# Routed experts: the gate of a row travels with the row it is gathered with

**Profiler page.** One profiled execution on the slowest core, in us unless ns is written; L12 is line 12 of the kernel. 1 busy time (PEld: TensorE's weight loads), 2 busy tenths in 40 slices (PEclk: granted clock), 3 DMA queues, 4 the chain that ended last, 5 costly groups with the idle time before them and its releaser, 6 DMA issues. The chain is left out here.

```text
span 1792.3 us, 35803 instructions; the slowest of 8 cores (1767.9 to 1792.3 us)
## 1 busy us (share of the span) xinstructions
PE 1283.7 (72%) x11964; PEld 1007.1 (56%) x11964; DVE 1182.4 (66%) x4178; ACT 839.6 (47%) x2478; POOL 797.6 (45%) x1188
## 2 busy tenths in 40 slices
PE   6777774776776774976445999648956768876868
PEld 4656653555554563973224776548844656655646
DVE  3568777999973986677995677656739544423432
ACT  3445554777753431553233788435611155222532
POOL 2789987666663743633432455526361010011000
PEclk9999996889867985998775999759967888877879
DMA  3000002330005001230023000142411210021000
GB/s 98 2 2 2 2 5 51 79 78 8 8 4 134 1 1 66 54 52 22 13 56 95 25 3 3 49 85 80 65 52 17 77 49 4 25 43 75 1 1 7
DMA packets 72565, 66.88 MB, mean 37 GB/s; under 512 B 15432, under 2 KB 65728, under 8 KB 71904
## 3 DMA queue, kind: packets, MB, share of 16 engines
q1 hardware_dynamic: 66784, 51.86, 10.9%
q0 software_dynamic: 5168, 11.87, 3.5%
q10 hardware_dynamic: 432, 0.86, 0.2%
HBM read 52.77 MB, written 11.80 MB: 36 GB/s over the span
## 5 line engine op out<-in xcount | busy, mean ns | idle before, releaser
L1768 DVE TENSOR_REDUCE L0self_mpad<-L0self_bank 128x8 f32<-128x1024 f32 x64 | 75.3, 1219 | 57.1 <-PE L0self_bank L1597 57.1
L3788 DVE MATCH_REPLACE8 topk_W<-topk_m,topk_W 128x120 f32<-128x120 f32 x384 | 98.5, 270 | 0.0
L3782 DVE MAX8 topk_m<-topk_W 128x8 f32<-128x120 f32 x384 | 79.8, 272 | 0.0
L1292 ACT ACTIVATE L1x_PT<-L1x_bank,L1x_rn 120x1024 f32<-120x1024 f32 x64 | 71.1, 1111 | 14.7 <-PE L1x_bank L1198 14.7
L1698 ACT ACTIVATE L0self_PT<-L0self_bank 128x1024 f32<-128x1024 f32 x64 | 62.1, 1021 | 33.7 <-PE L0self_bank L1610 33.7
L3652 PE MATMUL topk_bank<-topk_diag,topk_P 128*120 128x128 f32 x256 | 43.6, 324 | 32.3 <-issue 27.5
L1597 PE MATMUL L0self_bank<-L0self_B,L0self_A 32*128 32x256 f32 x512 | 38.6, 415 | 38.7 <-ACT L0self_PT L1698 38.7
L3609 POOL TENSOR_TENSOR topk_P<-topk_ex,topk_left 128x480 f32<-128x480 f32 x32 | 38.4, 1200 | 55.0 <-ACT topk_left L3712 55.0
L2464 POOL DMA_INDIRECT L1ffn_xb<-L1ffn_rows,L1ffn_source x39 | 40.8, 1045 | 41.4 <-DMA L1ffn_xb<-L1ffn_rows,L1ffn_source 23.6
L2464 POOL DMA_INDIRECT L0ffn_xb<-L0ffn_rows,L0ffn_source x39 | 40.3, 1032 | 42.1 <-DVE L0ffn_source L2747 13.0
L3652 PEld LDWEIGHTS topk_bank<-topk_diag,topk_P 128*120 128x120 f32 x256 | 37.1, 219 | 37.8 <-issue 37.5
(11 more groups left out here) (883 smaller groups left out, 4648.2 us busy)
## 6 DMA issues: line engine op xcount, KB each, us to landing
toeplitz<-s4d_kernel SPq DMA_DIRECT2D x8, 1024.0 KB
L3experts_table<-in_L_experts SPq DMA_DIRECT2D x8, 514.5 KB, 11.0
soft_table<-in_L_experts SPq DMA_DIRECT2D x8, 514.0 KB, 9.6
L0ffn_W<-in_L_experts_w SPq DMA_DIRECT2D x1, 4096.0 KB
L1ffn_W<-in_L_experts_w SPq DMA_DIRECT2D x1, 4096.0 KB
L0ffn_finished<-L0ffn_z SPq DMA_DIRECT2D x9, 256.0 KB
L1ffn_finished<-L1ffn_z SPq DMA_DIRECT2D x9, 256.0 KB
L0ffn_rows<-X SPq DMA_DIRECT2D x1, 2048.0 KB, 7.3
```

Source lines behind the costliest of these rows:

```text
L1292: act.activation(PTs[n % 2][:, own], scores[:, own, :].rearrange("k j (c t) -> k j c t", t=T), ACT.Exp, scale=rn[n % 2][0:K, 1:2]).then_in ...
L1768: dve.tensor_reduce(mpad[n % 2][:, own, 0:4], scores[:, own, :].rearrange("t j (c k) -> t j c k", k=T), AX.X, ALU.max).then_inc(max_ready, 1)
L3782: dve.max(m8[n % 2][:, q, h, :], W[n % 2][:, h, :] if q else scores[:, h, :]).then_inc(R.sorted_, 1)
L3788: dve.match_replace(W[n % 2][:, h, :], m8[n % 2][:, q, h, :], W[n % 2][:, h, :] if q else scores[:, h, :], TAKEN).then_inc(R.taken, 1)
```

**Old kernel.**

| | us |
|---|---|
| median of 3 runs | 1791.18 (1790.39 to 1811.89) |
| profiled execution, its own time | 1794.0 |
| its span, slowest core (core 5) | 1792.3 |
| spans of the 8 cores | 1767.9 to 1792.3 |
| stage L0ffn, first to last instruction | 678.5 to 800.4 |
| L0ffn: gates ready / indices ready / first gather | 685.8 / 700.6 / 700.9 |
| L0ffn: store of X, issue to landing | 678.5, 7.3 |
| L0ffn: GpSimd's table copies | 679.73 to 681.39 |
| L0ffn: products for the gates (VectorE) / gate matmuls (TensorE) / first addition | 705.59 to 709.8 / 712.90 to 714.95 / 715.37 |
| stage L1ffn begins | 1152.3 |
| L1ffn: gates ready / indices ready / last store of rows landed | 1176.3 / 1192.8 / 1182.9 |
| L1ffn: first gather issued / its transpose | 1193.1 / 1199.8 |
| L1ffn: first output ready / first addition / block 3 begins | 1208.6 / 1212.8 / 1214.3 |

**Computes.**

```python
# layer 0
logits = (x @ w_red) @ normalized(wg).T
gates = softmax(logits); idx = argmax(gates); score = gates[idx]
h = gelu(x @ w1[idx] + b1[idx]); y = h @ w2[idx] + b2[idx]
x = layernorm(x + y * score)
# layer 1
probs = softmax(x @ Wr + br); gates = max(probs); idx = argmax(probs)
xn = layernorm(x) * ln_g + ln_b
h = relu(xn @ W1[idx] + b1[idx]); y = h @ W2[idx] + b2[idx]
x = layernorm(x + y * gates)
```

**Patch.** X gets a 129th column. VectorE writes the gates there, the store takes X with the gates as rows of 129 values, and the gathered block brings the gate of each row along. The parts, products, matmuls and the reduction for the gates go away. The store of X now waits for the gates; in L1ffn it comes after half of the normalized rows. In L0ffn the three table copies are on ScalarE, after the exponentials; in L1ffn they stay on GpSimd.

```diff
@@ -157,7 +157,8 @@
         def sb(name, shape, dtype=F32):
             return stack.enter_context(nc.sbuf_tensor(name, shape, dtype))
 
-        self.X = sb("X", [T, B, D])
+        self.rows_of_X = sb("X", [T, B, D + 1])
+        self.X, self.gates = self.rows_of_X[:, :, 0:D], self.rows_of_X[:, :, D]
         self.ident = sb("ident", [128, 128])
         self.anti = sb("anti", [128, 128])
         self.identb = sb("identb", [128, 128], BF16)
@@ -2351,8 +2352,8 @@
     XS = 16
     XL = 3
     WL = 3
-    XO = 0 if first else D
-    RW = XO + D
+    XN = 0 if first else D + 1
+    RW = XN + D + (1 if first else 0)
     ROUND = 1.5 * 2.0 ** 23
     rows = nc.dram_tensor(f"{name}_rows", (T * B, RW), F32, kind="Internal").ap()
     finished = nc.dram_tensor(f"{name}_finished", (BLOCKS * 128, D), F32, kind="Internal").ap()
@@ -2380,15 +2381,13 @@
         ve1, rs1, shift1 = s.sb("ve1", [T, B]), s.sb("rs1", [T, B]), s.sb("shift1", [T, B])
         xn = s.sb("xn", [T, B, D])
     lg, eq = s.sb("lg", [T, B, E]), s.sb("eq", [T, B, E])
-    mx, sm, prob, least = s.sb("mx", [T, B]), s.sb("sm", [T, B]), s.sb("prob", [T, B]), s.sb("least", [T, B])
+    mx, sm, least = s.sb("mx", [T, B]), s.sb("sm", [T, B]), s.sb("least", [T, B])
     one, total = s.sb("one", [T, E, B]), s.sb("total", [T, E, B])
     incl, start, at_ = s.sb("incl", [T, E, B]), s.sb("start", [T, E, B]), s.sb("at", [T, E, B])
     ends, begins, shift = s.sb("ends", [T, E]), s.sb("begins", [T, E]), s.sb("shift", [T, E])
     pos, blk = s.sb("pos", [T, B]), s.sb("blk", [T, B])
     blk_b, lane_b = s.sb("blk_b", [T, B], BF16), s.sb("lane_b", [T, B], BF16)
     numbers_b = s.sb("numbers_b", [T, BLOCKS], BF16)
-    parts, rest, marked_p = s.sb("parts", [T, 3, B], BF16), s.sb("rest", [T, B]), s.sb("marked_p", [T, B, 3, BLOCKS], BF16)
-    share = s.sb("share", [128, BLOCKS])
     lanes_b, batch_b = s.sb("lanes_b", [T, 128], BF16), s.sb("batch_b", [T, B, BLOCKS], BF16)
     in_lane, in_block = s.sb("in_lane", [T, B, 128], BF16), s.sb("in_block", [T, B, BLOCKS], BF16)
     marked = s.sb("marked", [T, B, 2, BLOCKS], BF16)
@@ -2413,7 +2412,7 @@
     names = ("turned xT_by_act "
              "logits_psum logits_read step mean_var var_eps1 rstd1 mean_scaled shift1_ready xn_ready "
              "exps_in exps_ready one_ready sums_psum sums_read prob_ready in_block_ready in_lane_ready "
-             "bounds_in bounds_psum hot_ready b1_psum b1_ready offsets_ready index_psum source_ready split edges_set tables_ready parts_in parts_ready rest_ready marked_ready share_psum share_ready "
+             "bounds_in bounds_psum hot_ready b1_psum b1_ready offsets_ready index_psum source_ready split edges_set tables_ready "
              "rows_stored w_ready xb_psum xbT_ready h_psum h_ready y_psum z_ready stats_ready moments_ready var_eps rstd normed")
     R = type("Ready", (), {n: s.sem(n) for n in names.split()})
     x_in = [s.sem(f"x_in{k}") for k in range(XS)]
@@ -2426,12 +2425,18 @@
         @block.sync
         def _(sp):
             stored = rows.rearrange("(t b) d -> t b d", t=T)
-            sp.dma_start(stored[:, :, XO:XO + D], X[:]).then_inc(R.rows_stored, 16)
             if not first:
-                for g in range(GROUPS):
+                for g in range(GROUPS // 2):
                     side = slice(g * GR, (g + 1) * GR)
                     sp.wait_ge(R.xn_ready, (g + 1) * GR)
-                    sp.dma_start(stored[:, side, 0:D], xn[:, side, :]).then_inc(R.rows_stored, 16)
+                    sp.dma_start(stored[:, side, XN:XN + D], xn[:, side, :]).then_inc(R.rows_stored, 16)
+            sp.wait_ge(R.prob_ready, 1)
+            sp.dma_start(stored[:, :, 0:D + 1], core.rows_of_X[:]).then_inc(R.rows_stored, 16)
+            if not first:
+                for g in range(GROUPS // 2, GROUPS):
+                    side = slice(g * GR, (g + 1) * GR)
+                    sp.wait_ge(R.xn_ready, (g + 1) * GR)
+                    sp.dma_start(stored[:, side, XN:XN + D], xn[:, side, :]).then_inc(R.rows_stored, 16)
             core.load_following(sp)
             for g in range(NGROUPS):
                 k = norm_group(g)
@@ -2443,10 +2448,10 @@
             pool.memset(edges[:], 0.0).then_inc(R.edges_set, 1)
             pool.memset(b2_parts[:], 0.0).then_inc(R.edges_set, 1)
             given.wait(pool)
-            pool.tensor_copy(lanes_b[:], lanes_of[:]).then_inc(R.tables_ready, 1)
-            pool.tensor_copy(batch_b[:], batch_of[:]).then_inc(R.tables_ready, 1)
-            pool.tensor_copy(numbers_b[:], numbers[:, :, 0]).then_inc(R.tables_ready, 1)
             if not first:
+                pool.tensor_copy(lanes_b[:], lanes_of[:]).then_inc(R.tables_ready, 1)
+                pool.tensor_copy(batch_b[:], batch_of[:]).then_inc(R.tables_ready, 1)
+                pool.tensor_copy(numbers_b[:], numbers[:, :, 0]).then_inc(R.tables_ready, 1)
                 for half in range(2):
                     side = slice(half * B // 2, (half + 1) * B // 2)
                     pool.wait_ge(R.var_eps1, half + 1)
@@ -2469,15 +2474,6 @@
                 pool.tensor_tensor(rs[:, k[0]:k[-1] + 1], ve[:, k[0]:k[-1] + 1], core.neghalf[:, 0:len(k)], ALU.pow).then_inc(R.rstd, 1)
 
             pool.wait_ge(R.rows_stored, 16 * (1 if first else 1 + GROUPS))
-            pool.wait_ge(R.prob_ready, 1)
-            for part in range(3):
-                of = prob if part == 0 else rest
-                if part:
-                    pool.wait_ge(R.rest_ready, part)
-                pool.tensor_copy(parts[:, part, :], of[:]).then_inc(R.parts_ready, 1)
-                if part < 2:
-                    pool.wait_ge(R.parts_ready, part + 1)
-                    pool.tensor_tensor(rest[:], of[:], parts[:, part, :], ALU.subtract).then_inc(R.rest_ready, 1)
             pool.wait_ge(R.source_ready, 1)
             for k in range(LEAD):
                 gather(k)
@@ -2536,18 +2532,12 @@
                 last = pe.matmul(logits[:, f * BLOCKS:(f + 1) * BLOCKS], b1[:, f * 128:(f + 1) * 128], hot[0:E, :], start=True, stop=True)
             last.then_inc(R.b1_psum, 1)
 
-            def shares():
-                pe.wait_ge(R.marked_ready, 3)
-                for b in range(B):
-                    last = pe.matmul(sums[:, 0:3 * BLOCKS], in_lane[:, b, :], marked_p[:, b, :, :].rearrange("t a k -> t (a k)"), start=b == 0, stop=b == B - 1)
-                last.then_inc(R.share_psum, 1)
-
             def turn_block(k):
                 pe.wait_ge(x_in[k % XS], 16 * (k // XS + 1))
                 if k >= 2:
 
                     pe.wait_ge(R.xbT_ready, k - 1)
-                pe.transpose(tp[k % 2][:, 0:128], xb[:, k, 0:D], core.ident[:]).then_inc(R.xb_psum, 1)
+                pe.transpose(tp[k % 2][:, 0:128], xb[:, k, XN:XN + D], core.ident[:]).then_inc(R.xb_psum, 1)
 
             def up(k):
                 pe.wait_ge(R.w_ready, k + 1)
@@ -2580,8 +2570,6 @@
                 if k + 1 < BLOCKS:
                     up(k + 1)
                 down(k)
-                if k == 1:
-                    shares()
 
         @block.scalar
         def _(act):
@@ -2600,7 +2588,12 @@
                     normed_rows(g - GROUPS // 2)
             act.wait_ge(R.exps_in, 1)
             act.activation(eq[:], eq[:], ACT.Exp).then_inc(R.exps_ready, 1)
-            if not first:
+            if first:
+                given.wait(act)
+                act.activation(numbers_b[:], numbers[:, :, 0], ACT.Copy).then_inc(R.tables_ready, 1)
+                act.activation(lanes_b[:], lanes_of[:], ACT.Copy).then_inc(R.tables_ready, 1)
+                act.activation(batch_b[:], batch_of[:], ACT.Copy).then_inc(R.tables_ready, 1)
+            else:
                 act.wait_ge(R.shift1_ready, 2)
                 for g in range(GROUPS // 2, GROUPS):
                     normed_rows(g)
@@ -2700,7 +2693,7 @@
 
             dve.wait_ge(R.exps_ready, 1)
             link(dve.tensor_reduce(sm[:], eq[:], AX.X, ALU.add))
-            dve.reciprocal(prob[:], sm[:]).then_inc(R.prob_ready, 1)
+            dve.reciprocal(core.gates, sm[:]).then_inc(R.prob_ready, 1)
             dve.wait_ge(R.sums_psum, 1)
             before = sums[:, 0:E * B].rearrange("t (e b) -> t e b", e=E)
             link(dve.tensor_copy(total[:].rearrange("t e b -> t (e b)"), sums[:, E * B:2 * E * B]))
@@ -2760,20 +2753,13 @@
             dve.wait_ge(R.offsets_ready, 1)
             for k in range(WL):
                 expert_weights(k)
-            dve.wait_ge(R.parts_ready, 3)
-            for part in range(3):
-                dve.tensor_tensor(marked_p[:, :, part, :], in_block[:], parts[:, part, :].unsqueeze(2).to_broadcast([T, B, BLOCKS]),
-                                  ALU.mult).then_inc(R.marked_ready, 1)
             dve.tensor_copy(core.place[:], pos[:]).then_inc(R.step, 1)
             links[0] += 1
             dve.wait_ge(R.step, links[0])
-            dve.wait_ge(R.share_psum, 1)
```

(4 more changed lines are left out.)

**Predicted.** The prediction took TensorE to bound the 39-block loop in both routed stages. About 5 us gained in L0ffn plus 1 us in L1ffn made 6 us, 1791.2 to 1785 us, range 1779 to 1791.

**After the run.** Slower: a run takes 1.3% more time than it did.

The changed kernel took 1.0126 times the time of the kernel before (95% interval 1.0102 to 1.0151): about 22.6 us more on the 1791 us before, some 1814 us, where 1785 (1779 to 1791) were forecast. Its profiled execution has a span of 1812.9 us on core 3; the view of the cores shows the two dies apart.

What follows compares the result with a forecast made beforehand.

Steps and rivals of the forecast that it cites:

- by those rates 3 MB land near 1189 to 1192, just in time: L1ffn: X, started at 1176.3, and 1 MB of normalized rows land before the gathers could start at 1192.8.
- the 2 to 3 us counted for the next stage's loads: L1ffn: the next stage's loads are pushed into the first gathers, 2 to 3 us lost, so 1 us gained.
- The slower outcome that the prediction weighed: L1ffn: 516-byte pieces at half rate, stores landing near 1200, gathers 7 us late, 1795 us; no chance of its own.
- 3.5 us gained: L0ffn: without the gate matmuls block 3 can begin near 713.3 on TensorE, which had waited until 716.84.
- what the loop's start gains should last to its end: Both routed stages: TensorE bounds the 39-block loop, two microseconds a block, so a gain at its start is kept.
- The 3.6 us counted for L1ffn: L1ffn: the same wait for the gate matmuls as in L0ffn, worth 3.6 us there.
- the indices of L0ffn came 1.4 us earlier, as forecast: L0ffn: table copies on ScalarE speed up the multiply at line 2695, some 1.4 us off a serial chain.
- The store of X in L0ffn: L0ffn: the store starts near 686, takes 7.3 us and lands near 694, before the indices at 700.6.

**Why the prediction was wrong.**

**The main cause.** In the second routed stage (L1ffn) each row of the DRAM buffer is 129 values of X and 128 normalized values, a pitch of 1028 bytes, so that its pieces start and end at addresses that are no longer multiples of 64 bytes. The store of X then moved 89 to 96 GB/s in place of 288 with the DMA engines just as full: 98 ns a packet of 516 bytes against 29 ns for 512. Its data took 22.4 us, not 8, the normalized rows queued behind it, and the first gather was issued 62.2 us after the stage's start in place of 40.8. The stage took 167.1 us against 144.2: of the 22.9 us, 19.0 were there at the first addition of an expert's output. Two kernels take the parts apart. The old layout with the new, late order took 145.8 us for the stage and 0.9997 of the time before; the new layout stored at the old, early moment took 158.4 us and 1.0050. The changed kernel with rows padded to whole lines of 64 bytes brought the stage to 149.5 us, with the store of X at 36 ns a packet. With this stage alone put back as before it took 143.4 us and the whole 1.0028 of the time before, an interval that holds no change. The slow part is in DRAM: 512-byte pieces at the odd positions slowed as well, and X stored out of 516-byte rows in SBUF to the old positions took 28 ns a packet. Nor is a single odd piece slow: 512 of them stored with nothing else in the queue took 27 to 35 ns in the mean on each core. The cost showed when thousands were stored in a row, by all eight cores in the same stage; whether one core alone would see it no run shows.

**The step that failed: "by those rates 3 MB land near 1189 to 1192, just in time".** The prediction expected the late store of X and the 1 MB of normalized rows behind it to land before the indices were ready. It read the rate from stores of 512-byte pieces at a pitch of 1024 and carried it over to another layout; the stores held the gathers back until 21.7 us after the indices. The lateness was seen, and it is harmless at the old rate: by itself it cost 1.6 us, near the 2 to 3 us counted for the next stage's loads. The slower outcome that the prediction weighed named the right place, slow 516-byte pieces, but at half the rate; it was about a third, and the normalized rows, still 512 bytes each, slowed as well (104 ns with the early store). The gathers came 21.4 us late, where that outcome had 7.

The Trainium skill ("DMA: Bandwidth & Descriptors", Specifications) gives 512 bytes as the least transfer for the full line rate, with read-modify-write below it. By that rule alone the pieces of 516 bytes would have been fast; the trace has them more than three times slower, and the measurement decides. The Trainium skill ("Collectives: The Full Stack", the rules for kernel authors) aligns buffers to 32 bytes to keep the hardware from read-modify-write. What was measured fits it, whole lines of 64 bytes at 36 ns and odd positions at 98 ns, though the first odd pieces of a burst went at 27 to 35 ns; no run here tells 32 bytes from 64, or shows the mechanism itself.

**The step on the first routed stage: "3.5 us gained" by the missing gate matmuls, "what the loop's start gains should last to its end".** The head start was there: the first addition came 6.2 us earlier (39.0 to 32.8 us after the stage's start), 1.4 of it from the earlier indices. It didn't last. The second addition, whose output had been waiting in the kernel before, followed after 3.1 us and not 1.7, and at the 6th addition 3.6 us were left, at the 9th 2.9, at the last 2.3. TensorE bounds the middle of the loop, but VectorE meets the first normalization after seven more blocks, and GpSimd, which issues 20 gathers first, has not made the roots yet. With the normalization four blocks later, on the kernel with whole lines, L0ffn fell from 120.2 to 118.0 us and L1ffn from 149.5 to 142.9 (of these 6.6 us, some 2.4 are two cores that were granted 0.81 of the clock in the one profile and not in the other). In L1ffn VectorE's 9th addition then followed its 6th after 6.0 us in place of 13.6. The 3.6 us counted for L1ffn were there as well: with late stores at full rate the first addition came at 57.4 us without the gate matmuls and at 61.7 with them; at the 9th, 81.5 against 81.3, nothing was left. The wait for the roots left TensorE at half clock (0.50) for 7 to 10 us there. The wait is older than the change: in the kernel before it was 3.1 us in the mean in L1ffn, and 7.0 in the kernel with whole lines. With both mended the time was 0.9989 of the kernel before, so no gain is shown for the change even then; and since the later normalization was not tried on the kernel before, what part of the 118.0 us it owes to the change stays open.

**What held.** The multiply beside GpSimd's table copies fell from 1.86 to 0.42 us, and the indices of L0ffn came 1.4 us earlier, as forecast. The store of X in L0ffn, where rows of 516 bytes lie end to end on both sides, moved in 128 packets of 16512 bytes, a multiple of 64, and landed 6.5 us after its issue. The whole of L0ffn was 2.7 us shorter in the profiles; with the second routed stage put back it was no shorter (122.4 us), so this gain is within what profiles differ by.

**What stays open.** The stages account for the change in the spans: 22.9 us in L1ffn, 2.7 less in L0ffn and 3.8 more in the stage that follows (L2self), together 24.0 of the 24.5 us by which the mean span grew. The 3.8 us are 11.7 more on cores 0 to 3 and 4.2 less on the others, with a hole of 4 to 11 us in TensorE's work on each of the four. With L1ffn put back as before, those four cores still took 116.7 us for L2self, and in the kernel with whole lines and the later normalization, where X is wider still, 108.6; why is not shown.

**What to carry to other kernels.**

Before a column is added to rows in DRAM, work out where each piece starts and ends: padding to whole 64-byte lines brought the stores near their old rate here, though they carried more bytes. A transfer rate may be carried over from a profile only with its piece size and its positions. When a wait near the start of a loop is taken away, look in every engine's order for the next wait that the earlier arrival will run into, above all a value that a busy helper engine makes only after other work.

**What was not expected of the hardware.**

- Neighbouring pieces of 512 bytes slow down when only their positions change: 29 ns at a pitch of 1024, 104 ns at 1028 in the kernel with early stores. But the first 512 of them in the changed kernel, stored alone, took 27 to 35 ns. The DMA share reads 1.24 or 1.25 at 84 to 108 GB/s and 1.03 at 288, so a full share says nothing of the rate.
- Stores hold up their issuing engine: behind the late store of X the last four issues of normalized rows kept SyncE's queue 21.6 us in the mean over the cores (25.29 on core 3), and still 9.2 with the old layout in the same order; the next stage's loads left 46.3 and 33.9 us after the stage's start. Stored early in the old layout they left at 28.5.
- A wait of 3 to 8 us of VectorE in mid-loop went with about 7 us of TensorE at half clock on all eight cores of the changed kernel (L1ffn); with the wait gone, six of eight cores stayed at full clock through the loop, and the other two fell to half for 3.4 us, at 129 and 131 us.
